# A graph attention layer: which tiles of records ScalarE and SyncE store row by row, and when

### What is the reference?

```python
qkv = x @ qkv_w + qkv_b
q, k, v = split(qkv)                      # 4 heads of 8, 8 and 16
qe = q[s] * 8 ** -0.5 + (edge_attr @ q_rpe_w + q_rpe_b)
ke = k[t] + (edge_attr @ k_rpe_w + k_rpe_b)
ve = v[t] + (edge_attr @ v_rpe_w + v_rpe_b)
compat = einsum('ehd,ehd->eh', qe, ke)
ex = exp(compat - segment_max(compat, s)[s])
attn = ex / (segment_sum(ex, s)[s] + 1e-16)
out = layernorm(x + segment_sum(ve * attn, s))
```

### What was edited?

One tile in 40 (the last of every tenth unit) is stored row by row, in place of one in 64. Of its 128 rows ScalarE stores 80 and SyncE 48 (12 behind the loads of each of four pairs). ScalarE's rows begin 13 units after the tile's unit, not 9, and of the eight of a unit three stand behind the offsets, three behind the one-hots and two behind the records, where four and four stood before the table copy and before the records. There are four buffers for held records and offsets, not two. The loop's body holds 40 units, not 32; the first two places for such a tile are left out, so that 78 tiles are stored in this way and not 50.

```diff
-BODY = 32
-APART = BODY // 2
-SINGLE = (0, APART)
-N_SINGLE = 2 * (NCH // BODY)
-BY_ACT, BY_SP = 128, 0
+BODY = 40
+SINGLE = (0, 10, 20, 30)
+FIRST_SINGLE = 2
+SINGLE_UNITS = [BODY * b + first for b in range(NCH // BODY) for i, first in enumerate(SINGLE) if len(SINGLE) * b + i >= FIRST_SINGLE]
+BY_ACT, BY_SP = 80, 48
 ACT_ROWS = 8
-SP_ROWS = 16
-STAGE, FETCH, SP_FROM = 6, 7, 8
-ACT_FROM = 9
+SP_ROWS = 12
+STAGE, FETCH, SP_FROM = 6, 7, 9
+ACT_FROM = 13
+WINDOWS = 4
 ROW_BYTES = ROW * 4
-assert NCH % BODY == NU and APART % NU == 0 and BY_ACT + BY_SP == P
-assert BY_ACT // ACT_ROWS <= APART and BY_SP // SP_ROWS <= APART // PU
+assert NCH % BODY == NU and BODY % NU == 0 and BY_ACT + BY_SP == P and BY_ACT % ACT_ROWS == 0 and BY_SP % SP_ROWS == 0
         ...
-        held = [sb(f"held{i}", [P, ROW]) for i in range(2)]
+        held = [sb(f"held{i}", [P, ROW]) for i in range(len(SINGLE))]
         thirteen = sb("thirteen", [P, 1], I32)
-        offset = [sb(f"offset{i}", [P, 1], I32) for i in range(2)]
-        offset_row = [sb(f"offset_row{i}", [1, P], I32) for i in range(2)]
-        offset_dram = nc.dram_tensor("offset_dram", (2, P), I32, kind="Internal").ap()
+        offset = [sb(f"offset{i}", [P, 1], I32) for i in range(len(SINGLE))]
+        offset_row = [sb(f"offset_row{i}", [1, P], I32) for i in range(len(SINGLE))]
+        offset_dram = nc.dram_tensor("offset_dram", (len(SINGLE), P), I32, kind="Internal").ap()
         ...
-        act_rows_out = [[sem(f"act_rows_out{i}{k}") for k in range(2)] for i in range(2)]
-        sp_rows_out = [[sem(f"sp_rows_out{i}{k}") for k in range(2)] for i in range(2)]
+        act_rows_out = [sem(f"act_rows_out{i}") for i in range(len(SINGLE))]
+        sp_rows_out = [sem(f"sp_rows_out{i}") for i in range(len(SINGLE))]
         ...
-        UNROLLED = max(BODY, 4 * NU)
+        UNROLLED = 2 * BODY
         ...
-        def single_in(k, it, size, back):
-
-            for i, first in enumerate((0, size // 2)):
-                if (first + back) % size == k:
-                    body = it - (first + back) // size
-                    n = 2 * body + i
-                    if isinstance(n, int) and not 0 <= n < N_SINGLE:
+        def single_in(k, it, per_step, back):
+
+
+            size = BODY // per_step
+            for i, first in enumerate(SINGLE):
+                at = first // per_step + back
+                if at % size == k:
+                    body = it - at // size
+                    if isinstance(body, int) and BODY * body + first not in SINGLE_UNITS:
                         return None
-                    return i, n, body
+                    return i, len(SINGLE) * body + (i - FIRST_SINGLE), BODY * body + first, body - (i < FIRST_SINGLE)
             return None
         ...
-            def stage(i, n, body):
+            def stage(i, n, unit, earlier):
                 sp.wait_ge(offset_made, n + 1)
                 sp.sem_inc(sp_passed, 1)
-                sp.wait_ge(totalled, APART * n + 1)
+                sp.wait_ge(totalled, unit + 1)
                 sp.sem_inc(sp_passed, 1)
-                if not (isinstance(body, int) and body < 1):
-                    rows_landed(sp, i, body)
-                sp.dma_start(held[i][:, :], recs[0][:, CT - 1, 0:ROW]).then_inc(staged, 16)
+                if not (isinstance(earlier, int) and earlier < 1):
+                    sp.wait_ge(act_rows_out[i], 16 * BY_ACT * earlier)
+                    sp.sem_inc(sp_passed, 1)
+                    sp.wait_ge(sp_rows_out[i], 16 * BY_SP * earlier)
+                sp.dma_start(held[i][:, :], recs[SINGLE[i] % NU][:, CT - 1, 0:ROW]).then_inc(staged, 16)
                 sp.dma_start(offset_dram[i].rearrange("(p a) -> p a", a=1), offset[i][:, :]).then_inc(staged, 16)
             ...
-            def rows_out(i, n, k):
-                if k == 0:
+            def rows_out(i, n, part):
+                if part == 0:
                     sp.wait_ge(rowed, 16 * n + 16)
                     sp.sem_inc(sp_passed, 1)
-                first = BY_ACT + SP_ROWS * k
+                first = BY_ACT + SP_ROWS * part
                 sp.load(rows, offset_row[i][0:1, first:first + SP_ROWS])
                 for r in range(SP_ROWS):
                     row_out(sp, rows[r], first + r, i, sp_rows_out[i])
             ...
             def singles(k, it):
-                for k_out in range(BY_SP // SP_ROWS):
-                    found = single_in(k, it, APART, SP_FROM + k_out)
+                for part in range(BY_SP // SP_ROWS):
+                    found = single_in(k, it, PU, SP_FROM + part)
                     if found:
-                        rows_out(found[0], found[1], k_out)
-                found = single_in(k, it, APART, STAGE)
+                        rows_out(*found[0:2], part)
+                found = single_in(k, it, PU, STAGE)
                 if found:
                     stage(*found)
-                found = single_in(k, it, APART, FETCH)
+                found = single_in(k, it, PU, FETCH)
                 if found:
                     fetch(*found[0:2])
             ...
-            def times_13(i, n):
-                dve.wait_ge(filled, APART * n + 1)
-                if not (isinstance(n, int) and n < 2):
-                    dve.wait_ge(staged, 32 * n - 32)
-                dve.tensor_single_scalar(thirteen[:, :], place_i[0][:, CT - 1:CT], 13, ALU.mult).then_inc(scaled_13, 1)
+            def times_13(i, n, unit):
+                dve.wait_ge(filled, unit + 1)
+                if not (isinstance(n, int) and n < len(SINGLE)):
+                    dve.wait_ge(staged, 32 * n - 32 * (len(SINGLE) - 1))
+                dve.tensor_single_scalar(thirteen[:, :], place_i[SINGLE[i] % NU][:, CT - 1:CT], 13, ALU.mult).then_inc(scaled_13, 1)
             ...
-                    if j == 0:
-                        singles = sum(first < k for first in SINGLE)
-                        act.wait_ge(scattered[j], 16 * (CT * TURNS - 2) * it + 16 * (CT * (k // NU) - singles))
-                        act.wait_ge(staged, 64 * it + 32 * singles)
+                    mine = [i for i, first in enumerate(SINGLE) if first % NU == j]
+                    if isinstance(it, int):
+                        act.wait_ge(scattered[j], 16 * (CT * turn - sum(v % NU == j and v < u for v in SINGLE_UNITS)))
                     else:
-                        act.wait_ge(scattered[j], 16 * CT * turn)
+                        act.wait_ge(scattered[j], 16 * (CT * TURNS - len(mine)) * it +
+                                    16 * (CT * (k // NU) + sum((i < FIRST_SINGLE) - (SINGLE[i] < k) for i in mine)))
+                    found = single_in(k, it, 1, NU)
+                    if found:
+                        act.wait_ge(staged, 32 * found[1] + 32)
                 act.activation(recs[j][:, :, K0:REC + DH], ps_feat[j % 2][:, :, :], ACT.Copy).then_inc(kv_copied, 1)
             ...
-                    found = single_in(k, it, BODY, ACT_FROM + part)
+                    found = single_in(k, it, 1, ACT_FROM + part)
             ...
                 if single:
-                    rows_out(*single, 0, ACT_ROWS // 2)
+                    rows_out(*single, 0, 3)
                 act.wait_ge(counted, z + u + 1)
                 ...
                 if single:
-                    rows_out(*single, ACT_ROWS // 2, ACT_ROWS)
+                    rows_out(*single, 3, 6)
                 if not starts(u, 4):
                     ...
+                if single:
+                    rows_out(*single, 6, ACT_ROWS)
             ...
-            for u in range(NCH, NCH + APART):
+            for u in range(NCH, NCH + BODY):
```

More of the change, by code:

```diff
@@ L603, in sort_stage @@
         PART = NB // PARTS
-        sent = [sum(u * CT + m < REAL_TILES for u in range(c, NCH, NU) for m in range(CT)) - (N_SINGLE if c == 0 else 0) for c in range(NU)]
+        sent = [sum(u * CT + m < REAL_TILES for u in range(c, NCH, NU) for m in range(CT)) - sum(u % NU == c for u in SINGLE_UNITS) for c in range(NU)]
         UNITS = {False: 0, True: NCH}
@@ L627, in pair_steps @@
             with eng.Fori(UNROLLED // BODY, NCH // BODY) as it:
-                for k in range(APART):
-                    step(APART * it + k, k % NPS, TURNS * it + k // NPS, k, it)
+                for k in range(BODY // PU):
+                    step(BODY // PU * it + k, k % NPS, TURNS * it + k // NPS, k, it)
             for q in range(NP - NPS, NP):
@@ L634, in in_body @@
             return (at % size, at // size) if it is None else (k, it)
-        def single_in(k, it, size, back):
-            for i, first in enumerate((0, size // 2)):
-                if (first + back) % size == k:
-                    body = it - (first + back) // size
-                    n = 2 * body + i
-                    if isinstance(n, int) and not 0 <= n < N_SINGLE:
+        def single_in(k, it, per_step, back):
[5 more added lines that the diff above has]
```

(42 more changed lines are left out.)

### What does the profiler show before the change?

The page is one execution under the profiler, slowest core; times in us unless marked ns, Lnnn a source line. Parts: engine busy times, 40 slices in busy tenths (PEclk is TensorE's granted clock), DMA queues, the critical chain, the costliest instruction groups (busy, mean ns, idle before and its releaser), DMA issues. The chain is left out here.

```text
span 4741.4 us, 99348 instructions
## 1 busy us (share of the span) xinstructions
PE 3922.8 (83%) x18881; PEld 3525.4 (74%) x18881; DVE 3956.2 (83%) x17378; ACT 2852.3 (60%) x5384; POOL 3504.5 (74%) x3616
## 2 busy tenths in 40 slices
PE   7788888788888887888888888888888888679987
PEld 6787777777777777777777777777777777557765
DVE  7898888788878887888888888888888888679998
ACT  3566666566666665666666666666666666435556
POOL 1677777777777777777777777777777777768887
PEclk6555555555555555555555555555555555589999
DMA  7544444334444443434444444444343444689997
GB/s 196 145 142 138 132 133 140 128 134 134 134 134 134 134 134 127 141 127 138 130 134 134 134 134 133 134 132 134 128 139 130 133 134 135 130 350 385 365 351 257
DMA packets 345350, 765.93 MB, mean 162 GB/s; under 512 B 165682, under 2 KB 223987, under 8 KB 331695
## 3 DMA queue, kind: packets, MB, share of 16 engines
q1 hardware_dynamic: 210105, 387.89, 26.6%
q0 software_dynamic: 121920, 370.75, 22.2%
q10 hardware_dynamic: 12800, 2.69, 0.4%
HBM read 570.57 MB, written 187.77 MB: 160 GB/s over the span
## 5 line engine op out<-in xcount | busy, mean ns | idle before, releaser
L784 POOL DMA_INDIRECT rec_dram<-recs,place_i x3173 | 3043.1, 959 | 1001.7 <-issue 932.9
L971 PE MATMUL ps_feat<-w_in,edge_in 83*128 83x128 f32 x6464 | 1613.1, 431 | 262.5 <-ACT recs L994 252.0
L971 PEld LDWEIGHTS ps_feat<-w_in,edge_in 83*128 83x128 f32 x6464 | 1451.2, 329 | 305.9 <-ACT recs L994 209.1
L953 PE MATMUL ps_look<-free_rec,lo_hotT 128*128 128x98 f32 x6464 | 1610.1, 431 | 3.5 <-ACT lo_hotT L1016 2.7
L826 DVE SCALAR_TENSOR_TENSOR matches<-ids_b,digit,ps_const 128x128 bf16<-128x128 int16 (+3 forms) x3232 | 1568.2, 539 | 0.0
L953 PEld LDWEIGHTS ps_look<-free_rec,lo_hotT 128*128 128x128 f32 x6464 | 1473.9, 333 | 4.0 <-ACT lo_hotT L1016 2.9
L994 ACT ACTIVATE recs<-ps_feat 128x512 f32<-128x512 f32 x808 | 482.4, 597 | 579.9 <-DMA rec_dram<-recs,place_i 334.5
L943 PE MATMUL ps_cnt<-hi_hot,lo_hot 128*128 128x98 bf16 x3232 | 410.7, 278 | 414.6 <-ACT free_rec L1067 357.2
L943 PEld LDWEIGHTS ps_cnt<-hi_hot,lo_hot 128*128 128x128 bf16 x3232 | 240.9, 128 | 646.8 <-ACT free_rec L1067 584.1
L836 DVE CUSTOM_DVE_ANT_0 picked<-hi_hot,ps_look 128x98 f32<-128x98 bf16 x3232 | 628.6, 249 | 53.8 <-issue 50.4
L847 DVE SCALAR_TENSOR_TENSOR place_i<-first,rank 128x4 int32<-128x4 f32 x808 | 129.7, 160 | 628.9 <-ACT recs L994 617.8
(11 more groups left out here) (193 smaller groups left out, 2490.5 us busy)
## 6 DMA issues: line engine op xcount, KB each, us to landing
ids_b<-id_dram SPq DMA_DIRECT2D x404, 768.0 KB
rec_dram<-held ACTq DMA_DIRECT2D x6400, 0.4 KB
rec_dram<-recs,place_i POOLq DMA_INDIRECT x3173
edge_in<-in_attr SPq DMA_DIRECT2D x404, 72.0 KB
w_in<-kv_dram SPq DMA_DIRECT2D x404, 24.0 KB
qx_dram<-qx SPq DMA_DIRECT2D x7, 679.0 KB, 16.1
kv_dram<-kvt SPq DMA_DIRECT2D x14, 336.0 KB, 3.8
xt<-in_xT SPq DMA_DIRECT2D x14, 224.0 KB, 3.8
```

The source lines that it names most:

```text
L784: pool.indirect_dma_start(rec_dram[:, :], bass.IndirectOffsetOnAxis(place_i[j][:, m:m + 1], 0), recs[j][:, m, 0:ROW], None).then_inc(scatt ...
L953: last = nc.tensor.matmul(ps_look[j % NS][:, m, 0:NB], lo_hotT[jp % 2][:, edges_of(j, m)], free_rec[j % 2][:, :], start=True, stop=True)
L971: last = nc.tensor.matmul(ps_feat[j % 2][:, m, :], edge_in[jp][0:K_ROWS, tile], w_in[jp][0:K_ROWS, :], start=True, stop=True)
```

### How long did it take before?

| | us |
|---|---|
| median of 3 runs | 4748.87 (4742.4 to 4752.28) |
| profiled execution | 4743.15 |
| its span | 4741.4 |
| busy: TensorE / its weight loads / VectorE | 3922.8 / 3525.4 / 3956.2 |
| busy: ScalarE / GpSimd | 2852.3 / 3504.5 |
| sort loop, 1000 to 3000 us: TensorE / VectorE / ScalarE / GpSimd busy | 1662.6 / 1653.5 / 1245.5 / 1517.3 |
| granted TensorE clock in that stretch | 0.50 |

### Did it help?

Run time went down by 0.54%.

The changed kernel takes 4724.09 us (4 runs, 4719.9 to 4727.12) where the kernel before takes 4750.57 us beside it: a ratio of 0.9946, with a 95% interval of 0.9930 to 0.9962. It is 26 us faster. Measured once more on another occasion it took 4708.31 us beside 4742.01 us, a ratio of 0.9932 (0.9919 to 0.9946).

The account below looks back on a forecast made before the run. The prediction took GpSimd's back-to-back indirect stores in the sort loop to bound the kernel: 28 fewer at 1.263 us save 35 us, with nothing else on the path, giving 4714 us, range 4703 to 4742 us.

Parts of the forecast that it names:

- The main term: Sort loop: GpSimd's back-to-back indirect stores set the pace; 28 stores fewer at 1.263 us each save 35 us.
- The step that failed: the rows left at the end: End of the sort loop: rows left after the last unit should hide behind GpSimd's backlog, with no time added for them.
- The way to the other side: Sort loop: each single tile stalls ScalarE 7.18 us, GpSimd runs dry, about 4880 us; chance of slower 0.10.
- the prediction's own main line: Sort loop: GpSimd sets the pace; ScalarE's long waits for landed scatters, 179 us in 2000, are its spare time.
- The spare time of ScalarE: Sort loop: ScalarE needs 4.41 us a unit, GpSimd 4.93, half a microsecond spare; scatter waits shrink as GpSimd's work does.

### Why was the prediction right, and what it missed?

**The main term.** The prediction held that GpSimd's indirect stores set the pace, at 1.263 us each, and that 28 fewer of them are 35 us. That is what happened, and it is the main cause of the measured 26 us: GpSimd stayed back to back, 1580 stores in 2000 us with no gap over 0.3 us, and its last store started 35.1 us sooner (4116.8 us in place of 4152.0). With 39 fewer tiles stored by rows the last store came 48.6 us later than with 78, which is 1.25 us for each store. Between two kernels that both begin ScalarE's rows 13 units behind, one with 50 such tiles and one with 78, it moved by 37.0 us.

That the 35.1 us of the first profile match so well is luck: about 9 us gained at the start (below) were offset by stores of 962 ns on average in place of 959, which over 3145 stores are 9 us. In the second profile of the same kernel the stores took 959 ns, and the last one started 44.4 us sooner than before the change.

The Trainium skill, Perfetto Trace Analysis, section What "DMA-bound" means, counts as one kind of limit the sequencer that issues the DMAs, when its track is full of them, and in its section DMA Optimizations it suggests spreading DMAs over the engines that can issue them. GpSimd's track here, 1.263 us from store to store with 0.96 of it busy, agrees. Where the spreading ends for this program is shown by the kernel with two more of ScalarE's rows in each unit, which took 5878 us.

**The step that failed: the rows left at the end.** The prediction said that the rows left over after the last unit should hide behind GpSimd's backlog. They don't. 40 of ScalarE's rows come after the loop, and the last copy of records stands behind them; it starts 20.5 us after the end of the one before. On it hang VectorE's last places and its final comparison, which GpSimd waits for, and GpSimd stood still for 14.6 us. With only this copy moved ahead of the rows that gap was gone and the kernel took 4696.78 us (0.9907 of the kernel before) where the unmoved one took 4708.31 (0.9932) on another occasion. The difference of 11.5 us is rough; in the two profiles about 6 us are left of it once GpSimd has also waited for the rows themselves. In the first measurement the other two deviations, 9 us each way, cancel, and the loss at the hand-over remains: this is why the result is 26 us and not 35.

The step missed two things. The backlog was looked at as cover for the rows only, and not for the chain that waits behind them. And it was taken to be as long as before: when the left-over rows began, GpSimd had at most 14.9 us of stores before it, but 27.0 us in the kernel before with its rows 13 units behind, where as many are left over and the gap was 1.4 us. The profile of the changed kernel shows ScalarE, which feeds GpSimd, standing still shortly before the end:

```profile
4062.99 0.60 ACT L998 ACTIVATE recs<-ps_feat 128x512 f32<-128x512 f32 x1 [12.27 <-DMA offset_dram<-offset]
```

and for 5.8 us more at 4082.9 us. The first is a wait for the copies of a tile to `held` and of its offsets to DRAM, the second stands where ScalarE needs the fetched offsets of that tile (the second profile of the same kernel names them, with 4.6 us). SyncE issues these DMAs at a time when it also issues large stores of `qx`. In the two kernels with one tile in 64 ScalarE's long waits there are for landed scatters, which cost nothing while GpSimd is behind. That these stalls are what shortened the backlog was not tried by itself.

**A term that was left out: the early addresses.** The prediction didn't price the move of ScalarE's rows from 9 to 13 units behind. It has two effects. Made alone, in the kernel before, it took 4733.62 us in place of 4741.89: 8 us, and the profile shows them at the start, where GpSimd has no backlog and waited 20.4 us for VectorE in the first 400 us, and 10.1 with the move. And it is the condition for all the rest: with the rows back at 9 the changed kernel took 5300.66 us, because ScalarE then waits 12.1 us for each tile's offsets. 11 units would have done too: 4715.88 us, 0.9939 of the kernel before.

**The way to the other side.** The prediction named a fixed stall of ScalarE for each tile, of the size of the 7.18 us seen once before, with 4880 us and a chance of one in ten. The mechanism is real, and the change's late start of the rows is what keeps it away; without it the stall is larger, and so is the loss. The 7.18 us wait for landed scatters that the prediction took as its size is something else, and it was not seen only once: in the profile before, eight such waits of 3.6 to 7.2 us stand between 2000 and 2800 us, most of them 75 to 85 us apart, which is about the distance of two tiles stored by rows (16 units, 80 us). They are the spare time of an engine that is ahead, as the prediction's own main line had it: with half as many such tiles they grew to 473 us in 2000, and GpSimd never ran dry.

**The spare time of ScalarE.** The prediction had 4.41 us a unit against GpSimd's 4.93, so half a microsecond to spare, and said that the waits for scatters shrink only as GpSimd's work does. By that they should have gone from 179 to some 160 us in 2000; they went to 31.5 (66.4 in the second profile, 82.5 with only the end mended). The missing part lies in the new grouping of ScalarE's eight rows, three, three and two, whose effect on ScalarE the prediction did not price: with four and four as before, and all else as changed, the waits were 148.1 us, close to the forecast. With three, three and two the spare time stands as gaps at the turn of a unit, because the load of the next row numbers no longer runs beside the copy of the records. The time of the kernel was not shown to differ (4718.95 us with four and four). What is left was enough for this change; two more rows a unit in the three groups were too much (5877.82 us), and two groups with more rows were not tried.

### What carries over to other kernels?

When one engine is back to back, the price of taking an instruction from it is its period, gap included, and can be read from one line of the profile; then look at both ends of the loop, where the engine has no backlog or where somebody waits for a chain that stands behind work moved to another engine. Work of a sequencer that runs beside the instructions has a limit that busy time doesn't show: ScalarE was 60% busy and had room for 8 rows a unit and not, in three groups, for 10. When data come through DRAM to an engine that works in order, the distance between asking and using decides what the transfer costs: here nothing at 13 units and 12 us each time at 9.

### What did the runs show of the hardware?

A small DMA from ScalarE or SyncE costs its issuer 0.31 to 0.39 us (3 rows 0.94 or 1.18 us, 12 rows 4.6 us), but with the load of eight row numbers into registers in between it is 0.49 us a row (40 rows in 19.5 us). The stretch between the last row's issue and ScalarE's next activation, in which the numbers are loaded, is 0.9 or 1.05 us with 8 numbers, 1.4 or 2.7 with 10 and 1.6 or 3.5 with 14 (medians in the two kinds of unit).

The same loop ran with mean store times of GpSimd of 959 or of 962 ns in different executions, without any other sign in the profile that explains it, and 3 ns are 9 us over 3145 stores.

With SyncE's 3744 rows, and 28 more tiles and their offsets copied, the share of its queue rose from 26.6% to 34.4% of the DMA engines' time (33.6% in the second profile), while ScalarE's 6240 rows on the other queue account for 0.5%. The rise is no fixed price of a row: with 1872 rows of SyncE's and 39 tiles copied the share was 25.2%, less than in the kernel before, which has none. The loop's pace did not change with it.

A way of 128 offsets from SBUF to DRAM and back into one partition took 15.9 us from the first issue to the instruction that used them (2015.47 to 2031.39 us, beside the loop's other traffic).
